# Finding each node's tile by a sum of signs on ScalarE instead of a comparison on VectorE

**Profiler page.** One profiled execution on the slowest core, in us unless ns is written; L12 is line 12 of the kernel. 1 busy time (PEld: TensorE's weight loads), 2 busy tenths in 40 slices (PEclk: granted clock), 3 DMA queues, 4 the chain that ended last, 5 costly groups with the idle time before them and its releaser, 6 DMA issues. The chain is left out here.

```text
span 3211.9 us, 51357 instructions
## 1 busy us (share of the span) xinstructions
PE 2629.6 (82%) x12880; PEld 2064.9 (64%) x12881; DVE 2474.5 (77%) x5127; ACT 1306.5 (41%) x2946; POOL 1991.7 (62%) x2061
## 2 busy tenths in 40 slices
PE   6999488998989989999889999999985043799991
PEld 3444376776777777777777777777763043799991
DVE  5999588888888888888888888888885396244444
ACT  3665044444444444444444444444441042344440
POOL 2332677777777777777777777777774667223230
PEclk8999799999999999999999999999997555899996
DMA  7444788898888898889888888888885465222227
GB/s 212 146 146 145 264 248 275 273 275 273 270 267 270 270 275 272 271 274 272 272 277 271 271 275 274 273 270 273 266 276 171 127 226 203 69 71 70 71 72 247
DMA packets 374906, 724.66 MB, mean 226 GB/s; under 512 B 51877, under 2 KB 257361, under 8 KB 361300
## 3 DMA queue, kind: packets, MB, share of 16 engines
q1 hardware_dynamic: 233060, 339.26, 36.7%
q0 software_dynamic: 120496, 364.69, 34.0%
q10 hardware_dynamic: 21312, 20.29, 1.9%
HBM read 528.49 MB, written 197.72 MB: 226 GB/s over the span
## 5 line engine op out<-in xcount | busy, mean ns | idle before, releaser
L708 POOL DMA_INDIRECT arena<-q_d,arena x832 | 805.0, 968 | 253.6 <-issue 242.0
L706 POOL DMA_INDIRECT arena<-kv_d,arena x832 | 803.8, 966 | 254.8 <-issue 243.2
L791 PE MATMUL banks<-arena 128*128 128x256 f32 x3328 | 801.8, 394 | 42.7 <-DMA arena<-in_edge_cols 30.1
L791 PEld LDWEIGHTS banks<-arena 128*128 128x128 f32 x3328 | 655.6, 200 | 142.5 <-issue 24.0
L817 PE MATMUL banks<-arena 128*128 128x273 f32 x1664 | 485.1, 414 | 50.1 <-ACT arena L924 34.4
L924 ACT ACTIVATE arena<-banks 128x273 f32<-128x273 f32 x832 | 320.2, 398 | 338.8 <-PE banks L817 314.0
L817 PEld LDWEIGHTS banks<-arena 128*128 128x128 f32 x1664 | 280.7, 191 | 196.4 <-ACT arena L924 145.0
L1050 DVE TENSOR_TENSOR arena<-arena,banks 128x1024 f32<-128x1024 f32 x208 | 252.4, 1213 | 70.5 <-DMA arena<-q_d,arena 43.5
L1551 POOL DMA_INDIRECT y_d<-arena x105 | 115.4, 1099 | 290.4 <-DVE arena L1896 209.0
L1052 DVE TENSOR_TENSOR banks<-arena,banks 128x1024 f32<-128x1024 f32 x208 | 255.6, 1229 | 7.2
L1064 DVE TENSOR_REDUCE arena<-arena 128x32 f32<-128x1024 f32 x208 | 252.8, 1215 | 3.6
(11 more groups left out here) (289 smaller groups left out, 3923.8 us busy)
## 6 DMA issues: line engine op xcount, KB each, us to landing
part_d<-arena SPq DMA_DIRECT2D x104, 1092.0 KB, 8.6
arena<-in_edge_cols SPq DMA_DIRECT2D x104, 1024.0 KB
arena<-slot_d SPq DMA_DIRECT2D x105, 136.0 KB, 2.1
arena<-kv_d,arena POOLq DMA_INDIRECT x832
arena<-q_d,arena POOLq DMA_INDIRECT x832
kv_d<-arena SPq DMA_DIRECT2D x49, 256.0 KB, 2.0
arena<-y_d SPq DMA_DIRECT2D x7, 1792.0 KB, 10.1
arena<-in_L_ffn_W SPq DMA_DIRECT2D x16, 512.0 KB
```

What stands on the lines that cost most here:

```text
L706: eng.indirect_dma_start(kv[b][:, t], None, kv_d, bass.IndirectOffsetOnAxis(src_c[b][:, t:t + 1].bitcast(I32), 0)).then_inc(done, 16)
L708: eng.indirect_dma_start(q[b][:, t], None, q_d, bass.IndirectOffsetOnAxis(dst_c[b][:, t:t + 1].bitcast(I32), 0)).then_inc(done, 16)
L791: mm = eng.matmul(E_ps[h][:, t * D:(t + 1) * D], ea[b][:, c, e:e + P], we[:, c], start=c == 0, stop=c == KD - 1)
```

**Timings so far.**

| | before |
|---|---|
| median of 3 runs | 3215.37 us (3212.21 to 3219.17) |
| the profiled execution | 3213.64 us, its span 3211.9 us |
| busy over the whole span | PE 82%, DVE 77%, ACT 41%, POOL 62% |
| table load of ScalarE in prepare | 1283 ns, two per node tile (L397, L409) |
| Exp (L409), copy (L403), Sqrt (L397) on ScalarE | 416, 384, 294 ns |
| feature (L463), name_tile (L474) on VectorE | 414, 144 ns |

**Task.**

```python
xn = _layernorm(x, axis=-1)
q = (xn @ Wq + bq); k = (xn @ Wk + bk); v = (xn @ Wv + bv)      # graph attention
k_phi = _phi(xn @ mix_Wk + mix_bk); v_mix = xn @ mix_Wv + mix_bv
kv = jnp.einsum('blhd,blhe->bhde', k_phi, v_mix)                # state of the mixer
```

**Patch.** ScalarE computes Sign(node + 0.5 - end) over the 832 tile ends of the next node tile, behind its copy, with the sum of the signs as output. VectorE turns the sum into a count, sum / 2 + 416, in a column-wide operation that now stands between keys_values and queries; name_tile moves from ahead of queries to behind it. A column node + 0.5 is made once ahead of the loop, and the first tile's signs are taken there too.

```diff
             def pass_ends(i, b):
+                eng.activation(hits[b], ends, ACT.Sign, bias=half_up[:, bass.ds(i, 1)], scale=-1.0,
+                               accum_out=above[:, bass.ds(i, 1)]).then_inc(ends_passed, 1)
...
                 if not isinstance(i, int) or i < NT - 1:
                     columns(i + 1, 1 - b)
+                if not isinstance(i, int) or i < NT - 1:
+                    pass_ends(i + 1, 1 - b)
...
             columns(0, 0)
+            eng.wait_ge(ends_sb, 1)
+            eng.wait_ge(half_made, 1)
+            pass_ends(0, 0)
             drive(eng, step)
...
             def find_tile(i, b):
-
-                eng.tensor_scalar(hits[b], ends, node_f[:, bass.ds(i, 1)], 0.0, ALU.is_le, ALU.add,
-                                  accum_out=tile_f[:, bass.ds(i, 1)]).then_inc(tile_found, 1)
+                eng.wait_ge(ends_passed, i + 1)
+                eng.tensor_scalar(tile_f[:, bass.ds(i, 1)], above[:, bass.ds(i, 1)], 0.5, TILES / 2, ALU.mult, ALU.add)\
+                   .then_inc(tile_found, 1)
...
                     moments(i + 1, 1 - b, u + b)
-                find_tile(i, b)
                 mix_keys(i, b)
                 negative(i, b)
                 if not isinstance(i, int) or i < NT - 1:
                     normalise(i + 1, 1 - b, u + b)
                 keys_values(i, b, u)
+                find_tile(i, b)
+                queries(i, b)
                 name_tile(i, b)
-                queries(i, b)
                 mix_values(i, b)
...
             eng.wait_ge(ends_sb, 1)
+            eng.tensor_scalar(half_up, node_f[:], 0.5, None, ALU.add).then_inc(half_made, 1)
             eng.wait_ge(bias_made, 1)
             drive(eng, step)
```

More of the change, by code:

```diff
@@ L211, in prepare @@
     tile_f, cnt, dist = carve(NT), carve(NT), carve(NT)
+    above, half_up = carve(NT), carve(NT)
     rank_f, first_f, name_f = tables
@@ L217, in prepare @@
     firsts_made, turn_found = sem("firsts_made"), sem("turn_found")
+    ends_passed, half_made = sem("ends_passed"), sem("half_made")
     x_in = [sem(f"x_in{b}") for b in range(2)]
@@ L397, in deviation, with pass_ends @@
                 eng.activation(std[b], mom[b][:, 1:2], ACT.Sqrt, bias=eps[:]).then_inc(std_ready, 1)
+            def pass_ends(i, b):
+                eng.activation(hits[b], ends, ACT.Sign, bias=half_up[:, bass.ds(i, 1)], scale=-1.0,
+                               accum_out=above[:, bass.ds(i, 1)]).then_inc(ends_passed, 1)
             def columns(i, b):
```

**Outcome.** The kernel now needs 0.57% less time.

The changed kernel takes 3195.78 us (3194.1 to 3199.56, 4 runs) where the kernel before takes 3213.79 us (3211.37 to 3219.17, 4 runs): 18.0 us less, ratio 0.9943 with a 95% interval of 0.9926 to 0.9961. The profiled execution took 3199.56 us, its span is 3197.8 us.

The account below looks back on a forecast made before the run. VectorE was taken to bound the prepare loop, with TensorE 0.44 us behind. A turn 0.24 us shorter saves 11.5 us over 48 turns, about 0.5 us is given back: 3204.5 us, range 3198 to 3213.

Parts of the forecast that it names:

- the batch with what must follow it: Prepare loop: TensorE's 4.56 us batch, then VectorE's queries, name_tile and mix_values before the next batch, 5.54 us a turn.
- the sum's terms behind the batch: Prepare loop, after the 4.56 us batch: 0.10 + 0.33 + 0.08 + 0.41 + 0.06 us, for a turn of 5.54 us.
- The first estimate: Prepare loop: the hand-over from TensorE's batch to VectorE's queries, put at 0.10 us.
- The turn of before: Prepare loop of the kernel before: 5.78 us a tile between two starts of TensorE's product batch.
- The way to a slower kernel: ScalarE, prepare loop: Sign needs a third 1.28 us table load, turn about 6.2 us, 3235 us; little weight, slower 0.08.

**Why the prediction was right in its direction and too small.**

The main cause of the outcome is that VectorE, which set the turn of the prepare loop (5.81 us a tile), was relieved of 1.01 us of work a tile, more than the 0.33 us by which it lay behind the next ring, and the turn fell to that of the next ring, 5.47 us: TensorE's product batch of 4.56 us, then VectorE's queries and mix_values, which must end before the next batch may start. 44 turns at 0.333 us less make 14.6 of the 16.5 us that the stage got shorter in the two traces; the medians are 18.0 us apart.

- That the 1.01 us taken from VectorE wouldn't come back in full, and that the batch with what must follow it would set the turn, was right. With half the comparison (0.57 us) put back on VectorE the turn stayed at 5.47 us; with mix_values moved out of the ring it fell to 5.37 us.
- The step that failed is the size of the turn after the change: the sum's terms behind the batch were mis-sized. The prediction had 0.10 us from TensorE to VectorE, 0.33 + 0.08 us from queries to mix_values with name_tile between them, 0.41 us and 0.06 us, in all 5.54 us. The trace shows 0.04 us, 0.40 us, 0.41 us and 0.06 us: 5.47 us. The first estimate had no row beside it and is most of the error.
- The turn of before was taken from one stretch of two batches, 5.78 us. The turns alternate between 5.78 and 5.83 us, 5.806 us on average. Together with the point above the gain of a turn was put at 0.24 us and was 0.333 us; over the 48 turns of the prediction that is 4.5 us.
- The prediction had the first Sign and a new column, node + 0.5, give back 0.5 us ahead of the loop. That didn't show: the fourth tile's batch started 1.58 us sooner. One early tile waits for its x to land, and the comparison no longer stands behind that wait (0.97 us); x landed 0.64 us sooner in that one execution, which is no part of the change.
- The forecast of 3204.5 us started from 3215.37 us; the four runs of the kernel before give 3213.79 us, which is 1.6 us of the distance. The result, 3195.78 us, lies 2.2 us below the low end of the range of 3198 to 3213 us. With the measured turns alone the forecast would have been 3215.4 - 48 x 0.333 + 0.5 = 3199.9 us, inside the range; so the mis-sized turn is the largest part of the distance. The rest is the other start (1.6 us), what happened ahead of the loop, and the spread of the runs.
- On ScalarE the cost was right: Sign and the read of its sum take 1.07 us from start to end (1.0 us expected). That Sqrt would still start about when its moments are ready was not: the table load ahead of it now ends later than the moments, and Sqrt starts 0.10 us and 0.41 us behind them in turn, where it was 0.04 us before. ScalarE's idle time of 1.2 us ahead of Sqrt is used up whole. It cost nothing here, since VectorE doesn't need Sqrt's result until it is through with mix_keys and negative: in the later of the two turns the result is there at 207.50 us and is used at 207.81 us. The way to a slower kernel, a third table load, did not happen: a tile still has its two loads (1.28 us each) and no third.
- A thing that the prediction didn't see: VectorE's load before was partly contention. The product-and-sum operation of count_edges took 0.71 us beside GpSimd and 0.35 us when GpSimd's look-up and addition ran later. With only name_tile moved behind queries, and the comparison still on VectorE, a turn took 5.58 us, and the kernel's ratio to before was 0.9967 (0.9952 to 0.9981).

The two parts don't add up, since both relieve the same engine. A turn of the loop, from the traces:

| | name_tile ahead of queries | name_tile behind queries |
|---|---|---|
| comparison on VectorE | 5.81 us (the kernel before) | 5.58 us |
| signs on ScalarE | 5.41 us | 5.47 us (the change) |

Moving the comparison off VectorE is worth 0.39 us a turn with name_tile where it was, which is all of the gain; moving name_tile is worth 0.22 us when VectorE sets the turn, and costs 0.06 us when the ring does, where it stands in the way between queries and mix_values. With the signs on ScalarE and name_tile left ahead of queries the kernel took 3191.22 us against 3214.18 us. The 1.5 us between the stage (16.5 us) and the medians (18.0 us) lie within the spread of the runs.

**What to carry to other kernels.**

When an engine is relieved of work, name the next ring and add up its hand-overs from rows, one by one; here 0.07 us too much in the ring, counted 48 times, was 3.4 us of the 7 us by which the gain was underestimated. Read the turn over many periods, as a loop of two bodies alternates. And before work is moved off a full engine, look for operations on it that take longer than others of their shape, as one moved line that changes when another engine runs can give much of the same gain (here 0.22 of 0.33 us a turn). Last, check by how much the engine that takes the work over is still ahead of the next one that needs it: ScalarE had 1.2 us of idle time in a tile, and none was left.

**What the runs showed of the hardware.**

VectorE operations were held up by GpSimd, and it depends on which operation it is. The 127-column product-and-sum with two tensor inputs in SBUF took 0.71 us when GpSimd's look-up started some 0.5 us ahead of it with an addition queued behind the look-up (once 0.92 us, in an early tile), and 0.35 us when the look-up started 0.18 us ahead or after it. The 256-column minimum against a constant, SBUF to SBUF, took 0.29 us by itself; with GpSimd's look-up made to wait for count_edges, GpSimd's addition ran beside it, and it took 0.51 to 0.79 us. The 832-column comparison with a sum took 1.08 us in both cases: with name_tile alone moved it started at 207.30 us, while the addition ran from 206.90 to 207.63 us.

The Trainium skill, in SBUF — State Buffer under "Who interferes with whom", says that a VectorE instruction with two SBUF inputs contends with a GpSimd instruction that reads SBUF, that tensor_scalar can contend too, though not the form that writes out its accumulator, and that the loser blocks until the other is done. These traces agree with it in which of the three operations are held up: 0.71 against 0.35 us, 0.76 against 0.29 us, and 1.08 us in either case. The minimum also ends only behind the addition (at 211.36 and 211.20 us); the product-and-sum ends at 205.79 us, well ahead of the addition's recorded end at 206.37 us, so for it the traces don't show what it waited for.

What stays open: in the profile the addition starts 0.54 us behind the start of the operation that is held up, and so after the time at which that would have ended. Near the end of the loop the kernel before has the look-up as far ahead once more, but no addition behind it (and no moments on VectorE either); the timeline there:

```profile
314.85 1.02 POOL L315 DMA_INDIRECT arena<-in_dst,arena  x1 [3.98 <-DVE arena L474]
...
315.36 0.34 DVE L486 SCALAR_TENSOR_TENSOR arena<-arena,node_f 128x127 f32<-128x127 int32 x1
```

There the operation took 0.34 us, and with the signs on ScalarE and name_tile ahead of queries the same place shows 0.34 us too (look-up 0.52 us ahead, no addition). That points to the addition. Whether it or the end of the look-up holds the operation isn't settled: the recorded spans don't show it, and no run took one of them away alone.
